# A token-major key stage with an fp32 context sum, and the first query pair mixed in fp32

### What is the reference?

```python
def _L0_conv_ref(x, qkv_w, conv_w, conv_b, gamma, beta):
    qkv = jnp.einsum('oc,bchw->bohw', qkv_w, x).reshape(B, 3, HEADS, DIM_HEAD, N)
    q, k, v = (qkv[:, 0], qkv[:, 1], qkv[:, 2])
    q = jax.nn.softmax(q, axis=-2) * scale      # over the 32 channels of a head
    k = jax.nn.softmax(k, axis=-1)              # over the positions
    context = jnp.einsum('bhdn,bhen->bhde', k, v / N)
    out = jnp.einsum('bhde,bhen->bhdn', context, q)
    y = jnp.einsum('oc,bchw->bohw', conv_w, out.reshape(...)) + conv_b[None, :, None, None]
    mean, var = ...                             # of each channel over all positions
    return (y - mean) * jax.lax.rsqrt(var + EPS) * gamma + beta

def _L1_conv_ref(x, w_conv, w_se1, w_se_out):
    hid = jax.nn.silu(jnp.mean(x, axis=(2, 3)) @ w_se1.T)
    w_b = w_conv[None, :, :, 0, 0] + (hid @ w_se_out.T).reshape(B, O, C)
    return jnp.einsum('bihw,boi->bohw', x, w_b)

x = x + _L0_conv_ref(_gn(x), ...)
x = x + _L1_conv_ref(_gn(x), ...)
```

### Which lines change?

In the key stage one product gives keys and queries of 128 positions at once, token by channel, with the positions as stationary operand; both are read from PSUM. The maximum over positions is taken on VectorE, transposed on TensorE, reduced to the running maximum, turned into a row on TensorE and added to the keys ahead of the exponential. The context sum is one fp32 product of unsplit operands. The mean is subtracted from the chunk as it is split, so the query bias goes. The output's mean is taken out of the query covariance by one more product in the chain between the stages. Query pair 0 is multiplied directly in fp32, without a split, and its load is issued earlier into a slot of its own. In the final stage chunk 0 takes half 1 first, and the second matrix is made in the order 1, 0.

```diff
...
+        e_tok = work[:, 0:2 * T].rearrange("p (u t c) -> p u t c", u=2, t=NT)
         q_sb = work[:, 2 * T:4 * T].rearrange("p (u a d) -> p u a d", u=2, d=DH)
         q_tok = work[:, 2 * T:4 * T].rearrange("p (u t c) -> p u t c", u=2, t=NT)
         qT = work[:, 4 * T:6 * T].rearrange("p (u n) -> p u n", u=2)
...
-        e_hl = sb("e_hl", [P, NT, 2, P], F32R)
...
+        ws = sb("ws", [P, 2, NH, C], F32R)
...
-        ps_k = [PS[:, 0, :], PS[:, 7, :]]
-        ps_qc, ps_qt, ps_eT, ps_qT = PS[:, 1, :], PS[:, 2, :], PS[:, 3, :], PS[:, 4, :]
...
+        ps_qk = [PS[:, 2 * u:2 * u + 2, :].rearrange("p b (t c) -> p (b t) c", c=2 * HID) for u in range(2)]
+        ps_q, ps_k = ([ps[:, :, w * HID:(w + 1) * HID] for ps in ps_qk] for w in range(2))
+        ps_qT, ps_kmax, ps_krow = PS[:, 4, :], PS[:, 7, 2 * P:3 * P], PS[:, 7, 3 * P:4 * P]
+        ps_S, ps_gram = [PS[:, 5, 0:S1C]] * (NCH - 1) + [PS[:, 0, 0:S1C]], PS[:, 6, 0:2 * HID]
...
-            low_tokens(0)
...
+            def low(g):
+                pool.wait_ge(xm_ready, g)
+                pool.wait_ge(xh_ready, NH * g)
+                gp.tensor_tensor(xhl[:, g % 2, 1, 1, :], x_mid[:, g % 2, :], xhl[:, g % 2, 0, 1, :].bitcast(F32),
+                                 ALU.subtract).then_inc(xl_ready, 1)
+            low(1)
+            low(2)
+            for g in range(NCH - 1):
                 scale_q(g)
-                low_tokens(g + 1)
+                if g + 3 < NCH:
+                    low(g + 3)
                 low_q(g)
...
             scale_q(NCH - 1)
...
+            def high(g, h):
+                if g >= 2:
+                    act.wait_ge(qk_ps, g - 1)
+                sc.activation(xhl[:, g % 2, 0, h, :], x_sb[:, g, h, :], ACT.Identity, bias=NM[:, h:h + 1]).then_inc(xh_ready, 1)
...
+            def centred(g):
+                if g >= 3:
+                    act.wait_ge(xl_ready, g - 2)
+                sc.activation(x_mid[:, g % 2, :], x_sb[:, g, 1, :], ACT.Identity, bias=NM[:, 1:2]).then_inc(xm_ready, 1)
             def exp_k(g):
                 u = g % 2
...
-                sc.activation(e_k[:, u, :], ps_k[u], ACT.Exp, bias=shifts[:, (g + 1) % 3, 0:1],
-                              accum_out=k_sum[:, :] if g == NCH - 1 else None).then_inc(ek_ready, 1)
+                act.wait_ge(k_shift, g + 1)
+                sc.activation(e_tok[:, u, :, :], e_tok[:, u, :, :], ACT.Exp).then_inc(ek_ready, 1)
...
+            def copy_row(g):
+                act.wait_ge(krow_ps, g + 1)
+                sc.activation(k_row, ps_krow, ACT.Copy).then_inc(krow_ready, 1)
+            centred(1)
+            high(1, 1)
+            high(1, 0)
             for g in range(NCH - 1):
+                if g + 2 < NCH:
+                    centred(g + 2)
+                    high(g + 2, 1)
                 if g >= 1:
-                    copy_eT(g - 1)
...
-                    copy_qT(g - 2)
...
-                copy_qc(g)
...
+                    high_q(g - 1)
+                if g + 2 < NCH:
+                    high(g + 2, 0)
+                copy_row(g)
+                if g == 1:
                     act.wait_ge(vbias_ps, 1)
                     sc.activation(vbias[:, :], ps_vbias, ACT.Copy).then_inc(vbias_ready, 1)
...
-            copy_eT(NCH - 2)
...
+                exp_q(g)
+                exp_k(g)
+                rescale(g)
+                if g >= 2:
+                    copy_qT(g - 2)
...
-            mix_high(0)
+            act.wait_ge(acc_done, NCH)
+            sc.activation(z_diag, ident[:, :], ACT.Copy, scale=acc[:, C:C + 1]).then_inc(zdiag_ready, 1)
             act.wait_ge(sT_ps, 1)
             sc.activation(sT[:, 0, :], ps_sT[0], ACT.Copy, scale=RR[:, 0:1]).then_inc(sT_act, 1)
...
-            def project(dst, g, w):
...
-                        last = mm(dst, wqk[:, a, h, w * HID:(w + 1) * HID], xhl[:, g % 2, b, h, :],
...
-            def product_k(g):
-                pe.wait_ge(xl_ready, g + 1)
+            def project(g, tiles=range(NT)):
+                if g >= 1:
+                    pe.wait_ge(xl_ready, g)
+                    pe.wait_ge(xl_dve, NH + g)
                 if g >= 2:
...
-                project(ps_k[g % 2], g, 1).then_inc(k_ps, 1)
-            def product_q(g):
...
-                project(ps_qc, g, 0).then_inc(qc_ps, 1)
...
-            def transpose_k(g):
...
-            def transpose_q(g):
...
+                    pe.wait_ge(q_shift, g - 1)
+                    pe.wait_ge(k_shift, g - 1)
+                for t in tiles:
+                    n = 0
+                    for h in range(NH):
+                        if g == 0:
+                            pe.wait_ge(wh_ready, h + 1)
+                            pe.wait_ge(xl_dve, h + 1)
+                        for a, b in PARTS:
+                            if g == 0 and a == 1:
+                                pe.wait_ge(wl_ready, h + 1)
+                            last = mm(ps_qk[g % 2][:, t, :], xhl[:, g % 2, b, h, t * P:(t + 1) * P], wqk[:, a, h, :],
+                                      start=(n == 0), stop=(n == len(PARTS) * NH - 1))
+                            n += 1
+                if t == NT - 1:
+                    last.then_inc(qk_ps, 1)
+            def transpose_max(g):
+                pe.wait_ge(kmax_ready, g + 1)
+                transpose(ps_kmax, k_max, ident[:, :]).then_inc(kmax_ps, 1)
+            def row_of_max(g):
+                pe.wait_ge(negmax_ready, g + 1)
+                transpose(ps_krow, shifts[:, (g + 1) % 3, 0:1].to_broadcast([P, P]), ident[:, :]).then_inc(krow_ps, 1)
...
+            def product_S(g, tiles=range(NT)):
+                pe.wait_ge(ek_ready, g + 1)
+                pe.wait_ge(xt_in[g % 2], 16 * (g // 2 + 1))
+                if 1 <= g < NCH - 1:
                     pe.wait_ge(acc_done, g)
...
-                    mm(ps_S, e_hl[:, t, 0, :], high, start=(t == 0), stop=False)
-                    mm(ps_S[:, 0:C], e_hl[:, t, 0, :], low, start=False, stop=False)
-                    last = mm(ps_S, e_hl[:, t, 1, :], high, start=False, stop=(t == NT - 1))
...
+                for t in tiles:
+                    last = mm(ps_S[g], e_tok[:, g % 2, t, :], xt_v[:, g % 2, t, :], start=(t == 0), stop=(t == NT - 1))
+                if t == NT - 1:
+                    last.then_inc(S_ps, 1)
...
+            project(0)
+            project(1, range(1))
+            transpose_max(0)
+            project(1, range(1, NT - 1))
+            row_of_max(0)
+            project(1, range(NT - 1, NT))
+            product_S(0)
+            pe.wait_ge(spread_ready, 1)
+            for h in range(NH):
+                ins = mm(ps_vbias, spread[:, h, :], wT[:, h, 2 * HID:3 * HID], start=(h == 0), stop=(h == NH - 1))
+            ins.then_inc(vbias_ps, 1)
+            transpose_max(1)
+            row_of_max(1)
+            for g in range(2, NCH - 1):
+                project(g)
+                if g == 2:
+                    transpose_max(2)
+                    product_S(1, range(NT - 1))
+                    row_of_max(2)
+                    product_S(1, range(NT - 1, NT))
+                    pe.wait_ge(vbias_ready, 1)
+                    gram_matrix(0)
+                    transpose_back(0)
+                    continue
+                gram_matrix(g - 2)
+                transpose_back(g - 2)
+                transpose_max(g)
+                product_S(g - 1, range(NT - 1))
+                row_of_max(g)
+                product_S(g - 1, range(NT - 1, NT))
...
+            pe.wait_ge(mu_ready, 1)
+            transpose(ps_mu, mu[:, 0:1].to_broadcast([P, P]), ident[:, :]).then_inc(mu_ps, 1)
+            def mixed_first():
+                pe.wait_ge(q_in[raw_slot[0]], 16)
+                for h in range(NH):
+                    for c in range(2):
+                        last = mm(mix_ring[h][:, c, :], MT[:, h * P:(h + 1) * P], q_raw[0][:, c, :], start=True, stop=True)
+                    last.then_inc(ring_full, 1)
...
+            mixed_first()
+            pe.wait_ge(mtl_ready, 1)
+            pe.wait_ge(delta_ready, 1)
+            for n in range(1, PAIRS):
                 mixed(n)
...
+            def low_half(g, h):
+                v_.scalar_tensor_tensor(xhl[:, g % 2, 1, h, :], x_sb[:, g, h, :], NM[:, h:h + 1],
+                                        xhl[:, g % 2, 0, h, :].bitcast(F32), ALU.add, ALU.subtract).then_inc(xl_dve, 1)
             def low(g):
...
-                                 ALU.subtract).then_inc(xl_ready, 1)
+                dve.wait_ge(xh_ready, NH * g + 1)
+                low_half(g, 0)
...
             def maximum_k(g):
...
-                dve.wait_ge(k_ps, g + 1)
-                v_.tensor_reduce(shifts[:, g % 3, 1:2], ps_k[u], axis=AXX, op=ALU.max, negate=True)
+                dve.wait_ge(qk_ps, g + 1)
+                v_.tensor_reduce(k_max, ps_k[g % 2].rearrange("p t c -> p c t"), axis=AXX, op=ALU.max).then_inc(kmax_ready, 1)
+            def heads_of(q):
```

(140 more changed lines are left out.)

313 lines of the change are left out of this document (78 added, 235 removed).

### What does the profiler show before the change?

How to read it: one execution, slowest core, us unless ns; L and a number is a source line. 1 busy time by engine, 2 the same in 40 slices (tenths; PEclk the granted TensorE clock), 3 DMA queues, 4 the chain that set the end, 5 groups by cost and what they waited for, 6 DMA issues and landing times.

```text
span 419.0 us, 6114 instructions; the slowest of 8 cores (413.2 to 419.0 us)
## 1 busy us (share of the span) xinstructions
PE 354.2 (85%) x2046; PEld 303.2 (72%) x2046; DVE 317.7 (76%) x530; ACT 275.0 (66%) x491; POOL 266.4 (64%) x184
## 2 busy tenths in 40 slices
PE   0000069999999999999999997899999999999997
PEld 0000067799899889988998896787777788888885
DVE  3577685888888888888888885598883577777775
ACT  0300426999999999999999985589994344444441
POOL 2400002888988898889888984599995244444441
PEclk9999999999999999999999999899997999999999
DMA  7999969235455345534544454688681144444445
GB/s 193 304 342 330 333 187 228 90 119 140 121 150 148 107 124 151 146 109 124 153 115 144 121 150 130 208 236 267 186 212 45 52 200 199 189 183 187 198 200 202
DMA packets 24928, 73.57 MB, mean 176 GB/s; under 512 B 2624, under 2 KB 3008, under 8 KB 24640
## 3 DMA queue, kind: packets, MB, share of 16 engines
q1 hardware_dynamic: 24896, 73.17, 55.9%
HBM read 47.99 MB, written 26.21 MB: 177 GB/s over the span
## 4 chain that ended last, share of the span: by engine, by line
PE 79%; SPq 9%; DMA 6%; DVE 2%; ACT 1%; issue 1%; DVEq 0%; POOL 0%; ACTq 0%
PE PS L929 21%; PE PS L707 20%; PE PS L850 11%; SPq L257 9%; PE PS L725 6%; DMA x_sb<-x 4%; PE PS L757 3%; PE PS L766 3%; PE PS L758 3%; PE PS L745 3%; PE PS L759 3%; DMA xt<-q_dram 1%; PE PS L907 1%; PE PS L682 1%; DVE x_sb L1143 0%
## 5 line engine op out<-in xcount | busy, mean ns | idle before, releaser
L707 PE MATMUL PS<-xhl,wqk 128*128 128x512 f32 x384 | 104.8, 408 | 0.3 <-ACT wqk L506 0.3
L929 PE MATMUL PS<-xhl,e_hl 128*128 128x512 f32 (+1 forms) x378 | 84.7, 386 | 0.0
L929 PEld LDWEIGHTS PS<-xhl,e_hl 128*128 128x128 f32 x378 | 70.2, 188 | 14.3
L389 POOL TENSOR_TENSOR xt_hl<-xt,xt_hl 128x1024 fp32r<-128x1024 f32 x31 | 68.3, 2204 | 14.7 <-ACT xt_hl L534 14.7
L707 PEld LDWEIGHTS PS<-xhl,wqk 128*128 128x128 f32 x384 | 67.6, 189 | 11.9 <-issue 0.5
L460 POOL TENSOR_TENSOR xhl<-x_sb,xhl 128x512 fp32r<-128x512 f32 x32 | 41.7, 1305 | 51.3 <-ACT xhl L660 47.4
L396 POOL TENSOR_TENSOR work<-work,bn 128x512 f32<-128x512 f32 x32 | 58.5, 1827 | 21.4 <-DVE bn L1043 21.4
L660 ACT ACTIVATE xhl<-x_sb 128x512 fp32r<-128x512 f32 x62 | 39.0, 632 | 45.1 <-PE PS L929 45.1
L1184 DVE SCALAR_TENSOR_TENSOR x_sb<-PS,sm,x_sb 128x512 f32<-128x512 f32 (+1 forms) x65 | 46.0, 742 | 20.7 <-PE PS L929 20.6
L966 DVE BATCH_NORM_STATS2 bn<-x_sb 128x6 f32<-128x512 f32 x56 | 35.0, 682 | 16.9 <-DMA x_sb<-x 16.9
L685 PE MATMUL PS<-sm,group 128*128 128x2 f32 x2 | 0.6, 347 | 55.3 <-DVE sm L975 55.3
(11 more groups left out here) (217 smaller groups left out, 725.7 us busy)
## 6 DMA issues: line engine op xcount, KB each, us to landing
xt<-x_tok SPq DMA_DIRECT2D x32, 512.0 KB, 4.5
x<-x_sb SPq DMA_DIRECT2D x31, 512.0 KB, 2.7
x_sb<-x SPq DMA_DIRECT2D x12, 1024.0 KB, 23.1
q_dram<-work SPq DMA_DIRECT2D x32, 256.0 KB, 2.4
work<-q_dram SPq DMA_DIRECT2D x9, 512.0 KB, 5.8
x_sb<-x SPq DMA_DIRECT2D x7, 512.0 KB, 19.8
xt<-q_dram SPq DMA_DIRECT2D x7, 512.0 KB, 4.8
work<-se_w SPq DMA_DIRECT2D x4, 512.0 KB, 5.9
```

The costliest lines, as they stand in the source:

```text
L389: gp.tensor_tensor(xt_hl[:, :, S1C:S1C + C], xt_v[:, g % 2, :, :], xt_hl[:, :, 0:C].bitcast(F32), ALU.subtract).then_inc(xtl_ready, 1)
L707: last = mm(dst, wqk[:, a, h, w * HID:(w + 1) * HID], xhl[:, g % 2, b, h, :], start=(n == 0), stop=(n == len(PARTS) * NH - 1))
L929: last = mm(final(n, o, cols), WS[:, a, h, o * P:(o + 1) * P], parts[:, b, h, cols], start=(h == 0 and m == 0), stop=(h == NH - 1 and m == ...
```

### How long did it take before?

| what | value |
|---|---|
| time, median of 2 runs | 420.71 us (420.64 to 420.78) |
| the profiled execution's own time | 420.69 us |
| its span on the slowest core (5); all cores | 419.0 us; 413.2 to 419.0 us |
| mean granted TensorE clock of the cores | 0.988 to 1.0 |
| busy: PE, PEld, DVE, ACT, POOL | 354.2, 303.2, 317.7, 275.0, 266.4 us |
| load stage, key stage, between, mixing and final | to about 64, 64 to 253, 253 to 267, from 267 us |

### What happened to the run time?

Run time went down by 0.58%.

The changed kernel takes 0.9942 times as long as the kernel before, 95% interval 0.9925 to 0.9959: 2.4 us of 420.7, so about 418.2. In some executions of either kernel some cores show a lower granted clock over long stretches; such executions, and such cores of a trace, are left out here, which is why the plain median of the changed kernel's runs (435.84 us) says nothing of the change. The time is set by the slowest core: in the two profiled executions its span went from 419.0 to 417.4 us, while the mean of the eight spans went down by 0.6 us only.

The account below looks back on a forecast made before the run. TensorE was taken to bound the key stage. From 420.7 us, 3 came off that stage and 3.5 off the way to mixing, with nothing given back at pair 0: 414.2 us, between 408.5 and 421.0.

Parts of the forecast that it names:

- TensorE bounds the key stage: While keys and queries are made, TensorE is busy 40.00 of 40 us, so a chunk's change in TensorE work counts 31 times.
- a chunk gets 0.14 us shorter: Key stage, TensorE work of one chunk: projections -0.08, transposes -0.6, context product +0.54, together -0.14 us, -4 in all.
- three terms: Key stage, per chunk: projections 2.86 us against 2.94, transposes 0.8 less and 0.2 more, four fp32 context products 1.97 against 1.43.
- About 3 us over the stage: Key stage: of -4 us in all, -3 is kept.
- 1 us kept back for the handovers: Key stage: -3 kept of -4 us, as work passes between three engines and VectorE gains a shift and maximum work.
- 3.5 us less on the way to mixing: Between the stages: ScalarE no longer stands behind pair 0's high part and load, and the mean's products are folded in; -3.5 us.
- Pair 0 costs 3.9 us in fp32: Start of mixing: eight fp32 products of 512 columns, 3.9 us, replace the first pair's 4.59 us, so nothing is given back.
- The other side: Key stage: loop of shift, sums, scaling, high query and row copy closes at 6.4 us against 6.0, adds 12 us, gives 429.

### Why the prediction came out right on the key stage and wrong on the total

The main cause of the small gain: the change shortens the key stage by 3.1 us on every core and clears ScalarE's wait for the load of query pair 0, but it issues the store of query chunk 29 behind three query loads of 512 KB, and the store lands 6.9 to 8.3 us after its issue over the eight cores. The next copy into that chunk's buffer, of chunk 31's queries, waits for the store on ScalarE for 3.1 to 4.5 us. The copy of the mixing matrix stands behind it, and so does the sum over the queries that the covariance product now needs. TensorE idles meanwhile, and its clock falls to half before it starts query pair 0. With the store issued ahead of two of those loads, and nothing else changed, it landed in 2.1 to 2.6 us, the way from the last projection to pair 1 fell from 22.0 to 16.8 us (18.8 before the change), and the kernel took 413.5 to 414.2 us, 0.9888 of the time before on the same chip (0.9817 to 0.9959), instead of 0.9942. The two ratios' intervals overlap; it is the traces that tell the kernels apart.

The forecast was 414.2 us, 1.5% faster, in a range of 408.5 to 421.0; measured were 0.9942, some 418.2 us, a gain of 2.4 us and not of 6.5. Point by point:

- TensorE bounds the key stage, and a chunk gets 0.14 us shorter: right, and the size by luck. TensorE had no gap in 40 us before or after, and the chunk went from 6.00 to 5.84 us. But three terms were off and cancelled: twenty-four projections of 256 columns took 3.06 us, not 2.86; the six transposes that went saved 0.40 us, not 0.6; and the four fp32 context products took 1.56 us, not 1.97, which had been read with the last record's tail and a start from idle.
- About 3 us over the stage, with 1 us kept back for the handovers: right, 188.5 to 185.4. At 0.16 us a chunk, 31 chunks would have given 5.0 us. Most of the missing 1.8 us went in the first three chunks, which took 18.2 us where they took 17.5 before: TensorE waits 1.04 us there for the first exponential, and 0.61 and 0.79 us for maxima. Later it waits for nothing.
- 3.5 us less on the way to mixing, since ScalarE no longer stands behind the load of query pair 0: this step failed. Measured was +1.7 us (14.9 to 16.6). Its reason was sound. The product that gives the mixing matrix comes 9.2 us past the last projection, and not 11.3; the loss is behind it, 4.2 us to the covariance product, and not 1.4. And with that load and ScalarE's wait for it put back, in a kernel whose store is issued early, the stretch grew by 2.9 us. But the forecast put the new order of the lists, and the mean's sum in the chain, at nothing. In SyncE's list the diff moves the store of chunk 29 from ahead of pair 0's load to behind the loads of pairs 0, 2 and 1. In ScalarE's it moves the copy that needs the store from behind the matrix copy to ahead of it, and what this copy sums is now needed ahead of the covariance product. With the store early the stretch is 12.9 us, a gain of 2.0; the remaining 1.5 us of the forecast were too much.
- Pair 0 costs 3.9 us in fp32 in place of 4.59, so nothing is given back: both sizes were off. The split pair took 2.9 us on three cores and 4.4 on the other five, where the mean clock within it was 0.61; the 4.59 were read on one of these. The fp32 product takes 3.1 us at full clock, but it took 5.4 us in the mean of the cores, as the clock had fallen before it began. With seven idle products in TensorE's wait the stretch and pair 0 together took 19.5 us instead of 22.0, while ScalarE still waited 2.9 to 3.9 us.
- Nothing was forecast for the mixing of pairs 1 to 15, which gained 1.3 us. Before, TensorE waited 0.8 to 0.9 us for GpSimd's low parts on cores 4, 6 and 7; after, it shows no such wait there. These are the three cores on which pair 0 had run at full clock, so that the sixteen pairs took about 47.8 us on every core before, whatever the clock in the first; after, pairs 1 to 15 take 42.7 us on every core and a slow pair 0 is paid in full. That the unsplit pair 0 is the reason is argued, not tested.
- Nothing was forecast for the matrix of the second layer either, which took 1.0 us more. This is the clock again: on the cores where it stayed at 1.00 this part took 9.7 us in every one of these kernels, at a mean of 0.84 10.6 to 11.0, at 0.72 or 0.73 12.3 to 12.6. Before, six of the eight cores kept the full clock there, after, one. Why is open.
- The other side, a loop over VectorE and ScalarE that closes at 6.4 us, did not come: VectorE is busy 32.8 of 40 us, and every core ran the same 185.4 us.

Of the 5.2 us between the changed kernel and the one with the store issued early (22.0 and 16.8 us), 2.7 lie ahead of the covariance product, where the wait is, and 2.5 behind it, where the instructions are the same and only the clock differs (0.67 against 1.19 us for the covariance product, 3.1 against 6.0 us from pair 0 to pair 1 at the extremes).

### What carries over to other kernels?

When a diff reorders DMA issues, follow each one that somebody waits for soon, stores that free a buffer above all, and ask how many bytes stand ahead of it in the same queue at that moment. A wait of an in-order engine is paid by everything behind it in its list, so put what the critical chain needs ahead of what only frees or fills a buffer. And ask whether a new term pulls an old instruction into that chain: here the copy of chunk 31's queries was off it before, and the mean's sum put it on it. To copy the mixing matrix first would have left the covariance product waiting for that sum, by the trace; it was not tried. And price an idle stretch of TensorE twice: here 2.7 us of waiting cost 2.5 us more in slow products.

### What did the runs show of the hardware?

A 256 KB store landed 8.2 us after its issue behind three loads of 512 KB, all issued in the 3.9 us before it and none landed yet; issued 3.4 us behind one such load it landed in 2.4 us (core 0; 2.5 us on core 5 of the kernel before, with no query load ahead of it). The Trainium skill, "DMA: Bandwidth & Descriptors", section "Queues, rings and completion order", says that SyncE's transfers share one row of rings and that each DMA engine takes descriptors in ring order; by that rule a store has to queue behind earlier loads, and the traces agree.

The granted clock fell to 0.50, the lower of its two levels (1.2 GHz), after a stretch in which TensorE was busy 1.09 of 4 us, and was 0.50 for the next 8 us although TensorE was busy all of the last 4; in the 4 us behind these it was 0.72 in the mean. The Trainium skill, "TensorE: Matmul & The Clock Gate", section "What's actually happening", has it that the throttled clock is the default and activity releases it; the trace agrees in kind.

The fp32 product of 258 columns took 1.56 / 4 = 0.39 us in steady state, 3.3 times the 0.119 us of the split kind. The Trainium skill, "FP8 and Floating Point Precision", section "TensorE Precision Notes", gives true fp32 four passes; by that it would be 4 x 0.119 = 0.48 us, an estimate. The measurement is lower, and it decides.

GpSimd's scaling of the queries, the same instruction on the same 512 columns, took 1.90 us before and 1.05 us after. Before, VectorE's two-input subtraction from SBUF ran across it for 1.0 us; after, VectorE's work beside it reads PSUM. The kernel before shows both by itself: the same line took 1.05 us in the last two chunks (253.69 is one), where no such subtraction ran beside it. The lines of the kernel before, and then of the kernel after:

```profile
241.36 1.16 DVE L949 TENSOR_TENSOR xhl<-x_sb,xhl 128x1024 fp32r<-128x1024 f32 x1
...
241.52 1.90 POOL L396 TENSOR_TENSOR work<-work,bn 128x512 f32<-128x512 f32 x1 [0.44 <-DVE bn L1043]
...
253.69 1.05 POOL L396 TENSOR_TENSOR work<-work,bn 128x512 f32<-128x512 f32 x1 [0.61 <-DVE bn L1043]
```

```profile
166.47 1.05 POOL L391 TENSOR_TENSOR work<-work,bn 128x512 f32<-128x512 f32 x1 [1.81 <-DVE bn L1017]
...
167.12 0.69 DVE L977 TENSOR_REDUCE ctxm<-PS 128x128 f32<-128x512 f32 x1 [0.40 <-PE PS L685]
```

The Trainium skill, "SBUF — State Buffer", section "SBUF: two separate sides", says that a VectorE instruction with two SBUF inputs and a GpSimd instruction that reads SBUF exclude each other for a whole instruction. The trace agrees nearly: 1.0 us of overlap cost 0.85 us.
